# A long convolution in 32-token chunks, with its Toeplitz matrices made in PSUM

### Which function is being tuned?

```python
def _L0_attn_ref(u, A_log, B, C, D, delta, gamma, beta, freq_align, reward):   # u: [4, 1024, 256]
    A = -jnp.exp(A_log)                                     # 64 states
    powers = jnp.exp(k_idx[:, None] * (delta[0] * A)[None, :])
    K = jnp.einsum('ln,dn->ld', powers, C)                  # a causal kernel of 1024 taps per channel
    y = causal_convolution(u, K) + u * D                    # by FFT in the reference
    y = y * freq_align;  y[:, 0] += reward                  # the FFT pair written out
    return (y - y.mean(-1)) / jnp.sqrt(y.var(-1) + 1e-5) * gamma + beta
x = _layernorm(x + _L0_attn_ref(x, ...))                    # the stage that is changed
x = _layernorm(x + _L0_xattn_ref(x, ctx, Wq, Wkv, Wout, bout))   # 16 heads, causal, 154 context keys
x = _layernorm(x + _L0_ffn_ref(x, w1, w2, h1, h2, w3, scales))   # 1024 hidden
```

### Which lines change?

Chunks are 32 tokens, and the 256 channels lie in four groups of 64 on the four quadrants of 32 partitions. The Toeplitz matrices are made by 128 matmuls whose stationary operand is a sliding window over a row of powers, straight into PSUM; VectorE copies them to SBUF and adds D on the diagonal. x is loaded once, in natural order; 16 matmuls with blocks of the identity move it to chunk order. 256 matmuls of 32x32x32 on diagonal tiles multiply chunks and Toeplitz matrices. Carried states, the reward row and the 256 matmuls that return to token order all accumulate in the same four banks of PSUM, which VectorE then copies once. The high parts of the projection weights are rounded on ScalarE instead of VectorE, and the first layer norm's gamma and beta are applied by VectorE instead of GpSimd.

```diff
     def sync(sp):
...
-        for h in range(2):
-            sp.dma_start(U[T * h:T * h + T, CHUNKS * h:CHUNKS * h + CHUNKS, :],
-                         a["x_rev"].rearrange("(c p) d -> p c d", p=T)[:, :, HD * h:HD * h + HD]).then_inc(u_ld, 16)
...
-        sp.wait_ge(k_rd, 1)
-        sp.dma_start(m.kpad_dram[:, :], kk[:, :]).then_inc(k_wr, 16)
-        sp.wait_ge(k_wr, 16)
-        for h in range(2):
-            src = bass.AP(m.kpad_dram.tensor, D + HD * h, [[D, T], [D, T], [1, HD]])
-            sp.dma_start(TZ[T * h:T * h + T, :, :], src).then_inc(t_ld, 16)
+        sp.dma_start(params[:, :], a["params"][:, 0:PICK]).then_inc(par, 16)
+        sp.dma_start(X[:, :, :], a["x"].rearrange("(t p) d -> p t d", p=P)).then_inc(x_ld, 16)
...
     def vector(v):
...
+        for n, bank in enumerate(TZ_BANKS):
+            v.wait_ge(tz_mm, min(n, 2) + 1)
+            ls = slice(per * bank, per * bank + per)
+            v.tensor_tensor(TZ[:, :, ls], m.ps[:, bank, :].rearrange("p (l d) -> p d l", l=per), DD[:, :, ls],
+                            ALU.add).then_inc(tz_cp, 1)
...
+        times_c(v, CE[:, :, :, :], E_BANK).then_inc(part_rd, 1)
...
-            v.tensor_copy(high[:, :, :], raw[:, :, :]).then_inc(m.wsp, 1)
...
+            v.tensor_copy(Y[:, :, :].rearrange("p t (g b d) -> p b g t d", g=QT, b=BANKS)[:, b],
+                          m.ps[:, Y_BANK + b, :].rearrange("p (d g t) -> p g t d", g=QT, t=NT)).then_inc(y_ad, 1)
...
     def tensor(pe):
...
+        for i in range(C):
+            for g in range(QT):
+                h = g // 2
+                l = (i + C // BANKS * h) % C
+                half, first = slice(NS * h, NS * h + NS), CD * (l % (C // BANKS))
+                mm = nc.tensor.matmul(m.ps[C * g:C * g + C, l // (C // BANKS), first:first + CD],
+                                      window[half, C - 1 - l:2 * C - 1 - l], cta[half, CD * (g % 2):CD * (g % 2) + CD],
+                                      start=True, stop=True, tile_position=(NS * h, C * g))
...
+        part_sums(QT, E_BANK)
+        part_sums(1, G_BANKS[0])
...
+        for r in range(QT):
+            for g in range(QT):
+                rows = slice(C * r, C * r + C)
+                mm = nc.tensor.matmul(m.ps[C * g:C * g + C, r, :], m.ident[rows, rows],
+                                      X[rows, :, CD * g:CD * g + CD], start=True, stop=True, tile_position=(C * r, C * g))
...
+        for i in range(CD):
+            for g in range(QT):
+                d, rows = (i + DB * g) % CD, slice(C * g, C * g + C)
+                mm = nc.tensor.matmul(m.ps[rows, d // DB, C * (d % DB):C * (d % DB) + C], XC[rows, d, :], TZ[rows, d, :],
+                                      start=True, stop=True, tile_position=(C * g, C * g))
...
-                    mm = nc.tensor.matmul(m.ps[32 * c:32 * c + 2 * CHUNKS, k, T * q:T * q + T], U[:, :, d], TZ[:, :, d],
-                                          start=True, stop=True, tile_position=(0, 32 * c))
...
+        for b in range(BANKS):
+            pe.wait_ge(s1_cp, b + 1)
+            for d in range(DB):
+                for r in range(QT):
+                    mm = nc.tensor.matmul(m.ps[C * r:C * r + C, Y_BANK + b, QT * NT * d:QT * NT * d + QT * NT],
+                                          S1[:, DB * b + d, :], pick[:, r], start=False, stop=(d == DB - 1),
+                                          skip_group_check=True, tile_position=(0, C * r))
+            mm.then_inc(y_mm, 1)
```

More of the change, by code:

```diff
@@ L137, in convolution @@
-    R0 = big.take("pair_states_part", [P, NO, HD])
-    S1 = big.take("by_chunk", [P, BLOCKS, 512])
+    C, QT = 32, 4
+    CD = D // QT
+    BANKS = 4
+    DB = CD // BANKS
+    GT = 2
+    big, small = Area(nc, m.arena), Area(nc, m.attention_work)
+    TZ = big.take("toeplitz", [P, CD, C])
+    XC = big.take("x_by_chunk", [P, CD, C])
+    DD = big.take("d_on_diagonal", [P, CD, C])
+    transposed = Area(nc, big.next)
+    S1 = big.take("by_chunk", [P, CD, C])
+    CG = big.take("part_states_times_c", [P, QT - 1, CD, 2, NT])
@@ L145, in convolution @@
-    m.rest = m.arena + 4 * (T + 2 * CHUNKS) * HD + 4 * NT * D
+    assert transposed.next <= m.rest
     m.w = small.split("qkv_weights", [2, 3 * D])
     m.c = small.split("context_t", [2, M])
-    params = small.take("params", [P, PARAMS])
+    params = small.take("params", [P, PICK])
     ln_rows = small.take("layer_norm_rows", [P, 2, D])
[L151 to L154, removed]
+    reward = small.take("reward_row", [P, D])
@@ new lines, in convolution @@
+    reward2 = small.take("reward_of_first_tiles", [P, CD, QT, 2])
+    dg = small.take("d_and_fa_by_group", [P, 2, CD])
+    dfa = small.take("d_times_fa", [P, CD])
+    same = small.take("same_place_in_quadrant", [P, C])
+    up_row = small.take("one_to_tile_end", [P, P])
+    down_row = small.take("chunk_end_to_zero", [P, C])
+    to_end = small.take("to_part_end", [P, QT])
+    window = small.take("powers_window", [P, 2 * C - 1])
+    carried = small.take("powers_after_tile", [P, P])
+    prev = small.take("powers_to_part_end", [P, QT, NS])
@@ L167, in convolution @@
     rs = small.take("ln_rs", [P, 2, NT])
-    shift = small.take("ln_minus_mean_rs", [P, 2, NT])
+    shift = small.take("ln_minus_mean_rs", [P, NT])
     table = small.take("table_load", [P, 1])
@@ L185, in convolution @@
     v_dn = sem("kernel_step_done")
[L186 to L196, removed]
+    tz_mm = sem("toeplitz_part_done")
+    tz_cp = sem("toeplitz_part_copied")
+    part_mm = sem("part_sums_done")
+    part_rd = sem("part_sums_times_c")
+    xc_mm = sem("x_by_chunk_moved")
+    xc_cp = sem("x_by_chunk_copied")
+    sv = sem("pair_state_step")
+    sx = sem("tile_sums_selected")
+    cs_rd = sem("states_times_c_ready")
+    rw = sem("reward_selected")
+    carry = sem("carried_states_done")
+    s1_mm = sem("by_chunk_done")
     s1_cp = sem("by_chunk_bank_copied")
-    s2_mm = sem("by_token_block_done")
-    y_ad = sem("within_chunk_bank_added")
+    y_mm = sem("conv_out_bank_done")
+    y_ad = sem("conv_out_bank_copied")
+    xb_rd = sem("x_with_beta_ready")
+    w_hi = sem("projection_weights_high")
     st_rd = [sem(f"ln_stats_ready_{r}") for r in range(2)]
@@ L202, in convolution @@
     ln_s = [sem(f"ln_sd_ready_{r}") for r in range(2)]
[L203 to L207, removed]
+    rs_rd = [sem(f"ln_scale_ready_{r}") for r in range(2)]
+    sh_rd = sem("ln_shift_ready")
+    n_rd = sem("centred_times_gamma")
     n_gb = sem("residual_sum_ready")
@@ L313, in scalar @@
[L313 to L320, removed]
+        act.activation(window[:, 0:C], down_row[:, :], ACT.Exp, scale=z_col[:, 0:1]).then_inc(a_dn, 1)
@@ new lines, in scalar @@
+        act.activation(prev[:, QT - 1, :], z_row[:, :], ACT.Exp, scale=to_end[:, QT - 1:QT]).then_inc(a_dn, 1)
+        for i in range(1, QT):
+            act.activation(prev[0:C * i, i - 1, :], z_row[0:C * i, :], ACT.Exp,
+                           scale=to_end[0:C * i, i - 1:i]).then_inc(a_dn, 1)
+        act.activation(carried[:, :], up_row[:, :], ACT.Exp, scale=z_col[:, 0:1]).then_inc(a_dn, 1)
+        act.activation(decay[:, :], column(OWN_LAG, 3), ACT.Exp, scale=z_col[:, 0:1]).then_inc(a_dn, 1)
@@ new lines, in scalar @@
+        for r in range(QT):
+            act.wait_ge(xc_mm, r + 1)
+            act.activation(XC[:, :, NT * r:NT * r + NT], m.ps[:, r, :].rearrange("p (t d) -> p d t", t=NT),
+                           ACT.Copy).then_inc(xc_cp, 1)
+        act.wait_ge(part_rd, 1)
+        for o, col in ((0, SECOND), (1, FIRST)):
+            act.activation(CS[:, :, :, o::2], CE[:, :, :, 1 - o::2], ACT.Copy, scale=column(col)).then_inc(sx, 1)
+        act.wait_ge(w_ld, 48)
+        for high, low, raw in (m.w, m.c):
+            act.activation(high[:, :, :], raw[:, :, :], ACT.Copy).then_inc(w_hi, 1)
@@ L360, in vector @@
[L360 to L367 removed]
+        v.wait_ge(dg_ld, 16 * QT)
@@ new lines, in vector @@
+        v.tensor_tensor(dfa[:, :], dg[:, D_ROW, :], dg[:, FA_ROW, :], ALU.mult).then_inc(v_dn, 1)
+        v.wait_ge(pool, 5)
+        v.tensor_reduce(same[:, :], m.ident[:, :].rearrange("p (g l) -> p l g", g=QT), AX_X, ALU.add).then_inc(v_dn, 1)
+        v.wait_ge(v_dn, 5)
+        v.tensor_tensor(DD[:, :, :], same[:, :].unsqueeze(1).to_broadcast([P, CD, C]),
+                        dfa[:, :].unsqueeze(2).to_broadcast([P, CD, C]), ALU.mult).then_inc(v_dn, 1)
+        v.wait_ge(v_dn, 6)
+        per = C // BANKS
@@ L368, in vector @@
+        times_c(v, CG[:, 0], G_BANKS[0]).then_inc(part_rd, 1)
+        v.wait_ge(a_dn, 9)
+        v.wait_ge(part_rd, 1)
+        v.tensor_scalar(R0[:, :, :, :], CE[:, :, :, 0::2], other, None, ALU.mult).then_inc(sv, 1)
         v.wait_ge(sv, 1)
-        v.scalar_tensor_tensor(R[:, :, :], Eo[:, 1], own, R0[:, :, :], ALU.mult, ALU.add).then_inc(sv, 1)
+        pairs = "p d s j -> p (d s) j"
+        ce, r0, rj, cs = (x[:, :, :, :].rearrange(pairs) for x in (CE, R0, R, CS))
```

(135 more changed lines are left out.)

197 lines of the change are left out of this document (75 added, 122 removed).

### What did one profiled run look like?

One profiled execution on the slowest core, in us unless ns is written; L12 is line 12 of the kernel. 1 busy time (PEld: TensorE's weight loads), 2 busy tenths in 40 slices (PEclk: granted clock), 3 DMA queues, 4 the chain that ended last, 5 costly groups with the idle time before them and its releaser, 6 DMA issues.

```text
span 383.1 us, 4863 instructions; the slowest of 8 cores (370.0 to 383.1 us)
## 1 busy us (share of the span) xinstructions
PE 267.1 (70%) x1944; PEld 173.6 (45%) x1944; DVE 195.3 (51%) x360; ACT 138.8 (36%) x220; POOL 74.8 (20%) x89
## 2 busy tenths in 40 slices
PE   4970297457900922302998998998859999989991
PEld 3450297456900401100342442432346788768881
DVE  2350099995500962400585684689873369312015
ACT  2020075267600025201654553658754641102121
POOL 8220037152000000000110110111200624404321
PEclk9895599586865655555787885889996999999997
DMA  7699950000564772210564562000000000000001
GB/s 146 123 144 172 223 94 3 3 2 19 134 160 134 182 174 84 86 52 29 165 212 133 186 213 86 0 3 0 2 1 2 4 2 2 0 4 0 2 0 55
DMA packets 22912, 29.06 MB, mean 76 GB/s; under 512 B 2610, under 2 KB 19058, under 8 KB 22500
## 3 DMA queue, kind: packets, MB, share of 16 engines
q1 hardware_dynamic: 18116, 16.77, 20.0%
q10 hardware_dynamic: 4224, 11.68, 10.0%
q0 software_dynamic: 544, 0.22, 0.5%
HBM read 25.46 MB, written 3.26 MB: 75 GB/s over the span
## 4 chain that ended last, share of the span: by engine, by line
PE 47%; DMA 17%; SPq 15%; DVE 13%; ACT 4%; issue 2%; POOL 2%; DVEq 0%; POOLq 0%; ACTq 0%
PE psum L1421 15%; DMA q_rows<-minus_max_rows 8%; PE psum L1066 7%; PE psum L1049 6%; DMA k_scratch<-parts 5%; SPq L578 5%; PE psum L1474 5%; PE psum L1016 5%; SPq L241 4%; DVE qkv_weights_high L390 3%; SPq L243 3%; SPq L575 3%; PE psum L659 3%; DMA context_t_raw<-in_ctx_T 3%; PE psum L1510 2%
## 5 line engine op out<-in xcount | busy, mean ns | idle before, releaser
L942 DVE TENSOR_REDUCE max_partial<-psum 128x1 f32<-128x512 f32 (+2 forms) x112 | 65.7, 625 | 78.2 <-PE psum L1016 68.7
L902 ACT ACTIVATE probabilities<-psum 128x1024 f32<-128x1024 f32 (+3 forms) x72 | 51.2, 740 | 65.0 <-PE psum L1049 64.6
L1016 PE MATMUL psum<-k_rows,q_rows 100*128 100x512 bf16 (+2 forms) x160 | 49.4, 376 | 32.3 <-DMA q_rows<-q_scratch 31.1
L1049 PE MATMUL psum<-q_rows,k_rows 103*128 103x512 bf16 (+3 forms) x144 | 37.7, 357 | 28.3 <-DMA q_rows<-minus_max_rows 26.4
L1016 PEld LDWEIGHTS psum<-k_rows,q_rows 100*128 100x128 bf16 x160 | 16.5, 113 | 67.1 <-issue 27.5
L843 POOL TENSOR_SCALAR_AFFINE_SELECT probabilities<-probabilities 128x256 f32<-128x256 f32 x32 | 13.3, 418 | 167.0 <-ACT probabilities L902 167.0
L1066 PE MATMUL psum<-probabilities,v_rows 128*32 128x512 f32 (+3 forms) x288 | 32.7, 531 | 0.3 <-ACT probabilities L902 0.2
L1049 PEld LDWEIGHTS psum<-q_rows,k_rows 103*128 103x128 bf16 x144 | 12.4, 108 | 42.6 <-DMA q_rows<-minus_max_rows 28.2
L117 POOL TENSOR_TENSOR gated_low<-gated_raw,gated_high 128x512 fp32r<-128x512 f32 x14 | 18.1, 1289 | 52.0 <-ACT gated_high L1258 26.6
L490 PE MATMUL psum<-toeplitz,x_reversed 128*32 128x64 f32 x256 | 15.1, 433 | 18.6 <-DMA toeplitz<-kpad_scratch 18.6
L1421 PE MATMUL psum<-gelu_low,h_T_rounded 128*128 128x512 f32 x64 | 25.0, 391 | 1.9 <-DVE gelu_low L117 1.9
(11 more groups left out here) (207 smaller groups left out, 491.5 us busy)
## 6 DMA issues: line engine op xcount, KB each, us to landing
h_T_raw<-in_h_T ACTq DMA_DIRECT2D x16, 512.0 KB, 4.3
toeplitz<-kpad_scratch SPq DMA_DIRECT2D x2, 2048.0 KB, 27.9
w_T_raw<-in_w_T ACTq DMA_DIRECT2D x6, 512.0 KB, 13.9
k_rows<-k_scratch SPq DMA_DIRECT2D x4, 444.0 KB
k_scratch<-parts SPq DMA_DIRECT2D x4, 384.0 KB, 4.8
k_rows<-k_scratch SPq DMA_DIRECT2D x4, 296.0 KB
x_reversed<-in_x_rev SPq DMA_DIRECT2D x2, 512.0 KB, 6.9
x<-in_x SPq DMA_DIRECT2D x1, 1024.0 KB, 14.0
```

The lines of the kernel that those rows point to most:

```text
L902: act.activation(PR[:, gs % RPS, pr, :, off:512], m.ps[:, b0:b0 + 2, off:512], ACT.Exp).then_inc(e_dn, 1)
L942: v.tensor_reduce(mxp[:, h, tiles, c], bank.rearrange("p (a b) -> p a b", a=number), AX_X, ALU.max).then_inc(red, 1)
L1016: mm = nc.tensor.matmul(m.ps[:, bank, col:col + kn], Q[0:MASKED, HG * n + h, P * i:P * i + P], K[0:MASKED, HG * n + h, k0:k0 + kn], start= ...
L1049: mm = nc.tensor.matmul(m.ps[:, b0 + j, off:512], K[:, HG * n + 2 * pr + j, P * kt:P * kt + P], Q[:, HG * n + 2 * pr + j, off:512], start= ...
```

### What were the times without the change?

| | us |
|---|---|
| median of 3 runs (lowest to highest) | 383.01 (378.86 to 384.07) |
| profiled execution, span of the slowest core | 383.1 |
| spans of the eight cores | 370.0 to 383.1 |
| busy: TensorE / VectorE / ScalarE / GpSimd | 267.1 / 195.3 / 138.8 / 74.8 |

### Faster or slower?

Change in run time: +0.82%.

| | before | after |
|---|---|---|
| median of 20 runs (lowest to highest), us | 380.75 (377.45 to 395.56) | 383.21 (379.83 to 389.77) |
| ratio, with its 95% interval | | 1.0082 (1.0056 to 1.0108) |
| profiled execution, spans of the eight cores, us | 370.0 to 383.1 | 372.4 to 381.5 |
| first statistics of the convolution's output, eight cores, us | 71.6 to 73.1 | 66.8 to 76.3 |
| first projection of x, eight cores, us | 89.4 to 90.9 | 87.1 to 96.6 |

The change is 0.8% slower: 3 us, where 353 us had been forecast. Everything that it was seen to remove is gone (23.8 MB are moved instead of 29.06, and no engine waits for a Toeplitz load), and yet the output of the convolution is complete when it was before: at 72.4 us on the mean of the eight cores, against 72.1.

A forecast was written before the change was run, and what follows sets the result against it. The prediction took the convolution as a serial stage in front of everything else, mostly waiting. Output complete 29 us earlier and 1 us off the norms gave 383 - 29 - 1 = 353 us, range 344 to 364.

The forecast's parts named there:

- The DRAM trip and the queue behind it: Start of the convolution: two Toeplitz loads and small loads queued behind them, waited on from 11 to 45 us, taken away.
- the slowness beside the old by-chunk matmuls: Old by-chunk at 59 ns a record and the 12.77 us weight cast beside it: both slownesses expected to vanish with contiguous operands.
- Toeplitz matmuls, 256 records at 15 to 20 ns, end near 11: Making the Toeplitz matrices on TensorE, with x there at about 10 us: done near 11, their copies near 14.
- 512 records at 15 to 20 ns for each round of small matmuls: By-chunk and by-token matmuls in the convolution: 8 to 10 us for each round, by-chunk ending at 28 us.
- by-chunk from 18 us, 7 us after the Toeplitz matmuls: Before by-chunk: Toeplitz copies end near 14 us, then moving x to chunks takes 4 us, to 18.
- about 5 us for the carried states and the reward row: Between by-chunk and by-token: carried states and reward row take about 5 us, to 33.
- VectorE's state operations, which the forecast had over by 25 us: Eight wide state operations on VectorE, which the carried states wait for: should be over by 25 us.
- layer norms that "keep their 18 us or lose 2": Layer norms after the convolution: stay at 18 us or lose 2, as GpSimd's pieces leave the chain.
- Forecast for the complete output: 43 us: End of the convolution, after by-token and a last copy of 1 us: output complete at about 43 us instead of 72.
- The way to the slow side that the prediction named: 32-row tiles don't overlap, both small-matmul rounds cost 59 ns a record, 30 us each: output at 84, kernel 395 us; slower given 0.02.

### Why was the prediction wrong?

The prediction was 353 us (344 to 364); the kernel before took 380.75 us and the changed one 383.21, a ratio of 1.0082 (1.0056 to 1.0108).

**The main cause.** The convolution lost its wait for DRAM and got as long a time on TensorE, from two things: the supply of TensorE's own instructions, for which the forecast had no term, and matmuls of two shapes in turn, which it had counted as if they overlapped. The instructions cost a stop of 11.7 us on the slowest core in the matmuls that make the Toeplitz matrices, and stops of mostly 1.1 to 2.7 us all through the two rounds of 256 small matmuls (by-chunk, which multiplies chunks and Toeplitz matrices, and by-token, which returns to token order). The two shapes made the carried states take 17.3 us, and 5.1 to 5.8 us once ordered. Leaving out half of the small matmuls and ordering the carried states by shape brought the kernel to 355.3 us, against 379.9 of the kernel before beside it, and the end of the convolution's matmuls to 40.7 to 45.4 us, from 66.0 to 75.6 in the changed kernel. That this is near the forecast is luck in part: it leaves out half of the work of both rounds, which the forecast had counted with 8 to 10 us each, and still has a stop of 6.4 to 9.3 us in the Toeplitz matmuls.

**Right: what the change removes.** The DRAM trip and the queue behind it, 34 us of waiting, were gone, and so was the slowness beside the old by-chunk matmuls, which read with a step of 512 bytes. The cast of the weights took 12.8 us on VectorE beside the old ones, and 1.5 us on ScalarE, mostly beside the new ones. The copies of by-chunk results on ScalarE took about 3 us each beside the old ones; the new copies, 0.5 us, come after the matmuls. The old kernel itself has the comparison, on core 0, where the last copy fell after by-chunk (start us, us, engine, line, operation, and in brackets the idle time before it):

```profile
50.83 9.91 ACT L320 ACTIVATE by_chunk<-psum 128x512 f32<-128x512 f32 x3 [22.04 <-PE psum L490]
61.37 0.60 ACT L320 ACTIVATE by_chunk<-psum 128x512 f32<-128x512 f32 x1 [0.63 <-PE psum L490]
```

That the step of 512 bytes is what slowed them stays argued: no run changed it alone. GpSimd's addition of beta, which ran beside the cast as well, can't be all of it: on the slowest core the cast had already run for 5.9 us when that began at 53.8.

**Wrong: the step "Toeplitz matmuls, 256 records at 15 to 20 ns, end near 11".** The first 204 took 3.7 us, 18 ns each, as priced. Then TensorE stopped for 3.6 to 11.7 us, depending on the core, until a 16 KB packet of the instruction queue had come through DMA engines busy with x and the weights; on the slowest core the packet landed at 20.1 us and TensorE went on at 21.8. With the later loads held back, that stop was 0.7 to 1.7 us on all cores; a stop of 7.5 to 9.2 us then came up in the next phase, beside the loads that had been held back, and the kernel gained nothing that can be told from noise. The Trainium skill, "Runtime: NRT & Kernel Launch", section "Instruction fetch mechanics", says that the sequencer refills its instruction memory over a DMA queue of its own in blocks of 16 KB, 256 instructions, and calls the cost mostly hidden. The packets here have that size; the cost wasn't hidden.

**Wrong: 512 records at 15 to 20 ns for each round of small matmuls.** The 15 ns came from the old by-token matmuls, 224 records in 3.44 us. That row was not the whole loop; the rest of it, on the same core, came after a stop:

```profile
65.03 0.65 PE L501 MATMUL psum<-params,by_chunk 128*32 128x64 f32 x30 [1.16 <-issue]
```

All 256 records took 5.6 us there, 22 ns each, and 5.5 to 8.0 us on the eight cores, so a price close to that of the new rounds stood in the trace before. In the changed kernel 128 records ran in 1.3 us at the high clock and 1.9 at the low one, and the next 128 started 3.5 to 4 us after them: by-chunk took 11.6 us and by-token 12.3, 23 to 24 ns a record. Halving their columns changed nothing (10.7 to 11.2 us and 11.9 to 13.1 on the eight cores, 10.6 to 11.7 and 11.7 to 13.1 with all columns); halving their number brought 3.0 to 3.6 us and 4.9 to 5.2, and the kernel 363.3 us against 379.2 of the kernel before. The step was too low by about 2 us a round only, but the quantity behind it was another: instructions, not columns.

**Wrong: by-chunk from 18 us, 7 us after the Toeplitz matmuls.** The forecast named the copies and the move of x to chunks. The stretch took 9.1 us, and for 8.1 of them TensorE made sums of states (4.4 and 3.7 us), which the forecast doesn't name; the move itself took 1.1.

**Wrong: about 5 us for the carried states and the reward row.** They took 19.1 us. The forecast gives no working for the 5; they hold only if the two halves of the array, and the strips of 32 columns, work side by side. The kernel issues a matmul of 64 rows on 128 columns and then three strips, eight times, and each pair took 2.15 us at a granted clock of 0.50, the 1.2 GHz level. Issued by shape, the same matmuls took 5.1 to 5.8 us, the reward row 1.1 instead of 1.9, and the kernel 0.9804 (0.9682 to 0.9927) of the time before. The Trainium skill, "TensorEngine Tiling (Array Packing)", section "Key Properties", says that a change of tiling mode, and not only of the tile, drains TensorE. The trace agrees as far as it can: in the alternating order each matmul or three strips held TensorE for 1.15 and 1.00 us, and by shape one started every 0.46 and 0.24 us. The low clock is a second factor: a pair starts 1.16 us after the last at a granted clock of 1.00, so at the high clock the alternating order would still have taken about 9 us, an estimate from 8 pairs; by shape at that clock, with half of the small matmuls left out as well, it was 4.6 to 5.4 us. VectorE's state operations, which the forecast had over by 25 us, ended at 36; this cost nothing, as by-chunk held TensorE until 44.2.

**Wrong: layer norms that "keep their 18 us or lose 2".** They grew by 2.5 us on every core, 17.8 to 20.3, because GpSimd's and ScalarE's share went to VectorE, which is the fullest engine there. With the norms of the kernel before and the rest of the change, the stretch was 17.9 us and the kernel 1.0017 (0.9976 to 1.0058) of the time before. As the convolution's output was complete at the same time on the mean of the cores, this is most of the 3 us by which the change came out slower.

**The sum, on the slowest core.** Forecast for the complete output: 43 us; seen: 76.3. By-chunk began 14.6 us late (11.7 the stop, 0.8 the rest of the Toeplitz matmuls, 2.1 the stretch with the sums of states), by-chunk itself took 2 us more, the carried states 14, by-token with its copy 3. The way to the slow side that the prediction named, small matmuls at 59 ns a record, was not it: inside a burst they ran at 10 to 15 ns.

**Open.** What a kernel with all results and few enough instructions takes wasn't tried; the cut that stands for it leaves out half of the channels. Nor was it tried whether filling matmuls before the carried states would have held the clock. The kernel before issued 30 of them in its convolution, and the change dropped them: its by-token matmuls ran at a granted clock of 1.00, while the changed kernel stood at 0.50 from 38.4 to 65 us.

### What carries over to other kernels?

Count instructions as well as columns: where a loop issues matmuls of some 10 ns, TensorE's program itself has to arrive, here 256 instructions in 3.5 to 4 us and much later beside large loads; in the trace that is idle time with no releaser inside a loop without waits, and a packet of the instruction queue that lands 1.3 to 1.7 us before the restart. Take the price of a small matmul from a whole loop with its stops, and not from its longest row. Issue matmuls of the same shape together, all halves and strips of one shape before the next, and price the overlap of tiles only for such an order: here it took the carried states from 17.3 us to 5.1 to 5.8. Before moving work off a slow engine, ask which engine is fullest in that stretch: the slow one may have been free.

### What did the runs show of the hardware that was not expected?

- TensorE ran 128 records (256 instructions) in 1.25 us with 16 moving columns and in 1.27 with 32, and mostly stood still for 1.1 to 2.7 us after them with the data queues idle; beside x and the weights, which kept the 16 DMA engines busy throughout (a share of 1.03 of their time), it stood for 11.7 us.
- Eight matmuls of 64 rows on 128 columns and 24 strips of 32 columns took 17.3 us in turn and 5.1 to 5.8 us by shape; at a granted clock of 1.00 the figures are about 9.3 (estimated from 1.16 us a pair) and 4.6 to 5.4.
- The granted clock stayed at 0.50 for 17.3 us in which TensorE was busy for 17.22, all in alternating shapes; with the wide ones first it was at 0.55 over their 3.7 us and at 1.00 in the strips behind them. Busy time alone didn't bring it back.
- Beside the old by-chunk matmuls, whose moving operand has a step of 512 bytes, a cast of 1536 columns took 12.8 us on VectorE, and copies of 512 columns from PSUM on ScalarE about 3 us each; on the three cores where the last copy fell after by-chunk it took 0.60. No run changed the step alone.
